# Second layer norm of a GNN and mixture-of-experts layer: third tile's statistics ahead of the first tile's remainders, and all transposes ahead of all logits

**Profile.** One profiled execution on the slowest core, in us unless ns is written; L12 is line 12 of the kernel. 1 busy time (PEld: TensorE's weight loads), 2 busy tenths in 40 slices (PEclk: granted clock), 3 DMA queues, 4 the chain that ended last, 5 costly groups with the idle time before them and its releaser, 6 DMA issues.

```text
span 799.1 us, 12981 instructions
## 1 busy us (share of the span) xinstructions
PE 778.5 (97%) x4041; PEld 674.8 (84%) x4042; DVE 570.5 (71%) x900; ACT 449.7 (56%) x691; POOL 212.0 (27%) x241
## 2 busy tenths in 40 slices
PE   3999999999999999899999999999999999999998
PEld 3997899989999887899988888888888888888886
DVE  6876744657777766697345947999999894798467
ACT  4532433356766744634335846888887884687430
POOL 4465455422234220007100100111221110012043
PEclk9999999999999999999999999999999999999999
DMA  6543333423334333238855967999999996799147
GB/s 247 188 133 112 127 123 119 158 80 106 109 129 158 107 117 117 111 106 304 328 185 171 353 264 252 390 412 409 405 400 410 401 406 242 256 397 367 57 150 271
DMA packets 52119, 183.36 MB, mean 229 GB/s; under 512 B 8092, under 2 KB 8364, under 8 KB 51908
## 3 DMA queue, kind: packets, MB, share of 16 engines
q1 hardware_dynamic: 41364, 146.52, 49.9%
q0 software_dynamic: 10720, 36.38, 12.2%
HBM read 168.60 MB, written 20.03 MB: 236 GB/s over the span
## 4 chain that ended last, share of the span: by engine, by line
PE 93%; DVE 4%; DMA 1%; issue 1%; ACT 0%; SPq 0%; DVEq 0%; ACTq 0%
PE bank L1184 29%; PE bank L1185 28%; PE bank L1186 28%; PE bank L1428 2%; PE bank L1287 2%; PE bank L1276 2%; PE bank L1468 1%; PE bank L1191 1%; DMA res<-x 1%; DVE stats L961 0%; DMA raw<-weights 0%; PE bank L1197 0%; DVE res L957 0%; DVE ring L770 0%; DVE ring_tail L770 0%
## 5 line engine op out<-in xcount | busy, mean ns | idle before, releaser
L770 DVE TENSOR_TENSOR ring<-raw_more,ring 128x1024 fp32r<-128x1024 f32 x132 | 152.9, 1219 | 8.2 <-ACT ring L710 8.2
L1184 PE MATMUL bank<-ring,xgT 128*128 128x512 f32 x320 | 131.3, 410 | 0.0
L710 ACT ACTIVATE ring<-raw_more 128x1024 fp32r<-128x1024 f32 x124 | 124.7, 1060 | 5.4 <-PE bank L1186 5.1
L1185 PE MATMUL bank<-ring,xgT 128*128 128x512 f32 x320 | 126.7, 396 | 0.0
L1186 PE MATMUL bank<-ring,xgT 128*128 128x512 f32 x320 | 126.5, 395 | 0.0
L1184 PE MATMUL bank<-ring,ring_tail 128*128 128x384 f32 x352 | 120.7, 343 | 0.3 <-DVE dup_junk L836 0.3
L1186 PE MATMUL bank<-ring,ring_tail 128*128 128x384 f32 x352 | 117.9, 335 | 0.0
L1185 PE MATMUL bank<-ring,ring_tail 128*128 128x384 f32 x352 | 117.8, 335 | 0.0
L770 DVE TENSOR_TENSOR ring<-raw,ring 128x1024 fp32r<-128x1024 f32 x84 | 99.3, 1223 | 13.0 <-ACT ring L520 6.7
L770 DVE TENSOR_TENSOR ring_tail<-raw,ring_tail 128x1024 fp32r<-128x1024 f32 x56 | 74.3, 1331 | 21.1 <-ACT ring_tail L520 20.9
L492 POOL DMA_DIRECT2D y_dram<-y_sb x20 | 11.5, 576 | 276.8 <-ACT y_sb L688 276.8
(11 more groups left out here) (214 smaller groups left out, 1466.6 us busy)
## 6 DMA issues: line engine op xcount, KB each, us to landing
raw<-weights SPq DMA_DIRECT2D x140, 512.0 KB, 4.4
raw_more<-weights SPq DMA_DIRECT2D x132, 512.0 KB, 5.9
y_dram<-y_sb POOLq DMA_DIRECT2D x20, 512.0 KB, 6.9
y_dram<-x POOLq DMA_DIRECT2D x11, 512.0 KB, 3.7
res<-x SPq DMA_DIRECT2D x3, 512.0 KB, 4.1
xn_dram<-rows POOLq DMA_DIRECT2D x3, 512.0 KB, 2.9
out<-res SPq DMA_DIRECT2D x6, 256.0 KB, 4.8
mask_dram<-edge_w,edge_at POOLq DMA_INDIRECT x48
```

The source lines that it names most:

```text
L710: a.activation(hi(dst + k), raw_of(r), ACT.Copy).then_inc(hi_done, 1)
L770: return v.tensor_tensor(dst, src, f32(high), ALU.subtract)
L1184: mm(ps, l_hi, r_hi, start=start, stop=False)
L1185: mm(ps, l_hi, r_lo, start=False, stop=False)
```

**Old kernel.**

- time, median of 3: 800.81 us (800.09 to 801.12)
- profiled execution, own time: 800.72 us
- its span in the profile: 799.1 us
- TensorE matmuls, busy: 778.5 us, 97%
- VectorE busy: 570.5 us, 71%
- ScalarE busy: 449.7 us, 56%
- mean granted TensorE clock: 0.998 of full
- share of the chain that ended last: TensorE 93%, VectorE 4%

**Task.**

```python
x = x + gnn(layernorm(x), ...)                 # ends in out @ wo.T + bo
xf = layernorm(x)                              # the second norm
logits = xf @ gate_w.T                         # 16 experts
scores = sigmoid(logits)                       # then top-2 groups, top-4 experts, weights cw
shared = silu(xf @ Ws_g.T) * (xf @ Ws_u.T) @ Ws_d.T
y = einsum(silu(xf Wg_e) * (xf Wu_e), cw, Wd_e) + shared
x = x + y
```

**Patch.** VectorE no longer takes the remainders of the first tile (n = 2T and 2T+1) between the second tile's scale and the third tile's sum. The first half's remainder comes between the third tile's statistics and its scale, and all the others come after that scale. TensorE does the transposes of the third tile first, and then the logits of tiles 0, 1 and 2; before, the logits of tile 0 came ahead of those transposes. ScalarE's program and all the instructions themselves stay as they are.

```diff
--- before.py
+++ after.py
@@ -984,13 +984,11 @@
             second_stats(1)
             second_sum(2, 0)
             second_scale(1)
-            xT_split(2 * T, xn2T)
-            xT_split(2 * T + 1, xn2T)
             step(second_sum(2, 1))
             second_stats(2)
-            xT_split(2 * T + 2, xn2T)
+            xT_split(2 * T, xn2T)
             second_scale(2)
-            for n in range(2 * T + 3, 4 * T):
+            for n in range(2 * T + 1, 4 * T):
                 xT_split(n, xn2T)
             for p in range(P_GU + 2, P_GU + 4):
                 split(p)
@@ -1417,10 +1415,9 @@
             xT2(1)
 
             pe.wait_ge(gate_lo, 1)
-            logits(0)
             xT2(2)
-            logits(1)
-            logits(2)
+            for t in range(T):
+                logits(t)
             def x_turn(j):
                 pe.wait_ge(xg_in, 16 * j + 16)
                 for half in range(2):
```

**After the run.** New time over old: 1.0021, so close to no change.

The changed kernel took 801.59 us (median of 22 executions, 800.69 to 803.12), the kernel before 800.04 us (median of 22). The ratio is 1.0021 with a 95% interval of 1.0015 to 1.0028: slower by 1.2 to 2.2 us. The span of the profiled execution grew from 799.1 to 800.5 us. That execution took 802.08 us, above the median of its kernel; the profiled one of before took 800.72 us, above the median of its own.

What follows compares the result with a forecast made beforehand. It took one chain as the bound: VectorE's third-tile statistics, ScalarE's root and scaled rows, TensorE's transposes, then logits. Losing 1.4 to 1.5 us and gaining 0.6 made it 0.9 us slower: 801.7 us, range 800.6 to 803.0.

Steps and rivals of the forecast that it cites:

- 24 logit matmuls on the chain, 1.4 us, less an earlier start: First tile's logits fall behind the last transposes: 1.4 to 1.5 us lost, 0.6 us gained, so 0.9 us slower.
- The third tile's transposes 0.6 us sooner: On TensorE, the third tile's transposes start at about 324.65 instead of 325.25 us, a gain of 0.6 us.
- the right limit: ScalarE stood idle only 0.49 us before the root; ahead of that, the second tile's copies keep it busy.
- Newton steps that start where the root ends: VectorE's Newton steps, started at 323.23 us before, can start at about 322.6 us.
- The statistics themselves were expected about 1.2 us sooner: With both remainders (1.28 us) moved behind them, VectorE's third-tile statistics start about 1.2 us sooner.
- A low clock that ends where it ended before: TensorE's low clock again ends near 328.9 us; a few more matmuls run slowly, logits end near 331.7 us.
- A second low-clock stretch of about 3.4 us: A 3.2 us idle stretch slows logits and projections: 1.7 us more, about 803.4 us; slower by over 0.2% had 0.14.
- 80% for a change within 0.2%: Whole kernel: 0.80 for a time within 0.2% of before, 0.06 for faster and 0.14 for slower.

**Why the prediction was right in direction and took the loss for half of what it was.**

The main cause of the measured loss of 1.7 us (ratio 1.0021, 1.2 to 2.2 us) is twofold, and both parts come from one thing: TensorE's idle stretch ahead of the third tile's transposes was emptied of the first tile's 24 logit matmuls. First, these stand behind the transposes, on the chain. With the idle stretch filled by unused matmuls in both orders, so that the clock stayed full in both, the new order took 799.75 us and the old one 798.86 us (799.25 unfilled), and the stage from the first transposes to the shared projections 13.75 against 12.93 us: 0.8 to 0.9 us. Second, the idle stretch grew from 2.14 to 3.20 us, and with it the clock fell in every execution (33 of 33) instead of in 22 of 47, and in one of the two traces for about twice as long (nearly 7 us instead of 3.4). By the mean granted clock, 18 of the 33 executions are likely of that longer kind, and none of the 47 of before.

**The loss as 24 logit matmuls on the chain, 1.4 us, less an earlier start.** Right as a mechanism. In the two first traces the time from the third tile's transposes to the projections grew by 1.35 us, and the stage by 0.97 us against a forecast of 0.9; with both idle stretches filled it is 1.29 and 0.82 us.

**The third tile's transposes 0.6 us sooner.** They started 0.38 us sooner, and ScalarE's root 0.47 us. The prediction had the right limit: ahead of the root ScalarE is busy with the second tile's copies, and had only 0.49 us of idle time to give. In the changed kernel these copies end 0.02 us before the root. The gain was put at 0.6 us all the same. That fits Newton steps that start where the root ends (322.30 + 0.29 = 322.6 us in the kernel before), while VectorE starts them 0.15 us behind its end in both traces (323.08, then 323.23 us before; 321.77, then 321.92 us after). The other 0.09 us went between ScalarE's rows and the transposes: 0.96 us in the changed kernel, 0.87 before and in the new order with the clock full, where the transposes came 0.47 us sooner.

The statistics themselves were expected about 1.2 us sooner and started 0.48 us sooner (4.21 instead of 4.69 us after the first transposes), since VectorE then waited 0.63 us for the third tile's product, which TensorE had not ended. The remainders had stood partly in time that VectorE had to spare. This wait could have been worked out from TensorE's timeline; it cost nothing further here, because the statistics end at 321.45 us and ScalarE comes free at 321.46.

**A low clock that ends where it ended before, and so adds hardly anything to the difference.** This is the step that failed. The prediction read the clock from one trace of before and took it as a property of that order. It was one of the slower executions: in the kernel before, those with full clock averaged 798.95 us and the others 800.32 us (16 and 10 executions). The changed kernel has no executions of the faster kind. Its stage was 15.09 us with the low clock lasting about 3.4 us, 15.94 us with it lasting nearly 7, and 13.75 us with the idle stretch filled, so the clock costs it 1.34 or 2.19 us; in the order of before it costs 1.19 us (14.12 less 12.93), in 22 executions of 47, so 0.6 us on average. That leaves 0.8 to 1.6 us for the clock on top of the 0.8 for the order, a sum of 1.6 to 2.4 us. Weighted with the 15 executions of the shorter kind and the 18 of the longer one it is about 2.1 us, an estimate; measured were 1.7 and, in a second comparison on another chip, 1.8 us.

**A second low-clock stretch of about 3.4 us, 1.7 us more, as the strongest way to a slower time.** This did happen in part: of the two traces of the changed kernel one has it, and 18 of its 33 executions have the mean clock of that trace or less. It cost 0.85 us there, not 1.7, since about half of the added low clock lay over the idle stretch itself (it fell about 1.6 us before the transposes). It should have stood in the sum with a weight instead of aside.

**801.7 us, and 80% for a change within 0.2%.** 801.59 us lies in the range. That the number fits so closely is partly luck, as two misses cancel: the loss was 0.8 us larger than forecast, and the kernel before had a median of 800.04 us over 22 executions rather than the 800.81 us of the first three. The ratio of 1.0021 lies just past the 0.2% that was given 80%, and its interval of 1.0015 to 1.0028 does not decide on which side the change lies.

**The length of the idle stretch as the cause of the clock's fall** was tested by itself: with 24 unused matmuls put into it, and the real ones still behind the transposes, the idle stretch was 1.68 us, 8 of 11 executions kept full clock, and the changed kernel went from 801.99 to 800.22 us although it did more work. Either part of the change by itself has a long idle stretch and low clock in every execution: TensorE's part alone (the logits behind all transposes) left 3.67 us of idle time and took 801.58 us beside 799.25 of before; VectorE's part alone (the first tile's remainders behind the third tile's statistics) made the first tile's logits wait 2.95 us for their remainders and took 800.89 us. The end of the kernel is no cause of the loss: TensorE's last matmul came 464.7 to 464.9 us after the first shared projection in all eight traces, and the last sums came 1.3 us later in only one of the two traces of the changed kernel. What decides in an execution whether the clock falls, and for how long, stays open beyond this: the unused matmuls both shorten the idle stretch and add work ahead of it, and no run separates the two.

The Trainium skill, page "TensorE: Matmul & The Clock Gate", section "Part 1: The HAM clock gate", says that the gate's activity window is free-running, so that "it doesn't reset when your kernel starts". The runs fit this, though none tests it: the same program showed low clock for 3.4 us and for nearly 7, and the kernel before both kinds of execution. The section "HAM oscillation — how this bites in real kernels" of that page of the Trainium skill warns of longer idle gaps than the 2.14 us of the kernel before; here that gap let the clock fall in 22 of 47 executions, and the measurement decides.

**What to carry to other kernels.**

Independent work that stands in an idle stretch of TensorE saves its own time and also keeps up the clock for what follows; before moving it out, price both. An earlier start of a chain is worth only what the next engine in it can take up: here ScalarE had 0.49 us of idle time to give, however early the statistics came. And where a time depends on the clock after a gap of some microseconds, read the granted clock of many executions before taking one trace's clock for the rule.

**What the runs showed of the hardware.**

- The clock fell in 3 of 11 executions with an idle stretch of 1.68 us, in 22 of 47 at 2.14 us, and in all of 48 at 2.95 to 3.67 us. The first two shares do not differ clearly, with so few executions; the last does from both.
- The same program had the clock at its lower level for 3.4 us in one trace and for nearly 7 us in another.
- Matmuls with only 16 columns of weights and 128 moving columns kept the clock full when they filled the stretch: all 22 executions of the two filled kernels had 0.999 or 1.00.
- Adding 24 unused matmuls to the changed kernel made it faster by 1.8 us between the medians (801.99 to 800.22 us), by 1.2 us from the two ratios.
